# A gated cross-attention layer: values kept on chip, heads packed two to the 128 rows, maximum subtracted by a matmul of its own

## The chip, the core and the metric

The kernel runs on one core of one Trainium2 chip. Five engines work side by side and wait for each other by semaphores: TensorE (PE, matmuls into the eight PSUM banks; its weight loads are listed as PEld), VectorE (DVE), ScalarE (ACT), GpSimd (POOL) and SyncE (SP, which here issues nearly all DMAs). The metric is the device time of one execution in microseconds (us), median of several runs.

## What is computed

`x` is 4 batches of 512 rows of 256; `ctx_512` is 4 batches of 512 rows of 128. There are H = 16 heads of D = 16.

```python
q, k, v    = heads(ln(x) @ Wq + bq), heads(ln(x) @ Wk + bk), heads(ln(x) @ Wv + bv)
y          = softmax(causal(q k^T / 4)) v
qc, kc, vc = heads(ln(x) @ Wcq + bcq), heads(ctx @ Wck + bck), heads(ctx @ Wcv + bcv)
y          = y + softmax(qc kc^T / 4) vc
x          = x + tanh(g_xattn) * (y @ Wp + bp)
x          = x + tanh(g_ffn) * ffn(ln(x))      # 8 experts, the best 2 of each row
```

## The kernel before

The work has three stages, one after the other.

**Projections.** For each of the B = 4 batches: `x` is loaded (`load_x`, L346), DVE takes its statistics (L591 to L600) and, with a reciprocal root from POOL (L453), normalises it into `xn` (`normalise_x`, L607). PE transposes `xn` and the context (`turn`, L801, L805) and multiplies them by the weights as sums of half-precision high and low parts (L829, eight tiles for queries and keys of both attentions; L836, four tiles for the values). ACT writes a tile's high part (L531), DVE its low part (L619) into `pj_out`, and the values into `v_out` (L628). SP stores both to DRAM (`store`, L309 and L314): sixteen DMAs of 128 KB and four of 512 KB a batch, in order. ACT may not overwrite `pj_out` before the stores of the batch before have landed. `x` of batch b+2 is asked for behind the stores of batch b on SP's queue.

**Attention.** A step is a group of four heads of one batch; there are 4 steps a batch, 16 in all. `load_group` (L323, L326) brings a group's queries, keys and values from DRAM by nine DMAs: `q_st` and `k_st` hold rows 0 to 63 with high and low parts in four combinations of 16 rows, and `v_st` the values, each head in 32 columns whose later ones are 1, so that the product with the values also gives the row sums. Rows 64 to 127 are constants that POOL writes once, when its last root of the projections is done (L464, L466): zeros for the queries, ones for the keys. A head's (negated) row maximum lies in row 127 of the queries, so the score matmul over 128 rows (L972) subtracts it by itself. It gets there so: PE computes all scores once in the other orientation over rows 0 to 95 (`scores_for_max`, L857 and L862; for the causal ones a 128x128 matmul of an identity and `future` adds the mask, L859), DVE reduces each tile to its maximum (L677 to L684), PE transposes the maxima (`turn_max`, L883), DVE copies them to `maxrow` (L689), and SP copies `maxrow` to row 127 by two DMAs (`max_rows`, L378). PE waits for these (`s_maxrow`) at the head of a step.

The maximum tiles of later groups are woven into the units of the present step: a step has 8 units (4 key tiles of the causal attention, 4 of the cross attention), and in a unit PE does two score pairs (four heads into PSUM banks 0 to 3), between them and behind them up to six "ring" tiles (maxima, transposes, output projections) through the three PSUM banks 4 to 6, and the product with the values of the unit before (`values`, L934: four heads side by side, each a stationary operand of 128 rows by 32 columns, float32). The tables `FIRST`, `SHARED` and `FINAL` say how many maximum tiles each unit has. A ring tile waits until DVE has freed the bank that was used three tiles before (`s_free`). ACT takes the exponentials of a score pair (L565), POOL sets the upper triangle of a diagonal tile to zero (L485).

Before the first step all 26 maximum tiles of group 0 and the transpose of its maxima run alone; then the 8 maximum tiles of the first unit are issued, and then PE waits for `s_maxrow`. Middle batches run in loops of the engines (`Fori`), the first and the last are written out.

**Experts.** The last stage routes the rows and runs the experts (from L1040 on). The change does not touch it.

The line that waits, and the score matmul, before:

```python
pe.wait_ge(s_maxrow, b * 128 + 32 * (g + 1))
...
last = pe.matmul(bank[:, j, 0:T - q0], k_st[:, g, half, j, kt * P:(kt + 1) * P],
                 q_st[:, g, half, j, q0:T], start=True, stop=True)
```

Of the kernel before, what the change touches and what calls it, by code (L numbers as in the profile page):

```python
# [19 lines left out]
def flamingo_layer(nc, x, ctx_512, g_xattn, g_ffn, Wk, bk, Wq, bq, Wv, bv, Wck, bck, Wcq, bcq,  # L20
# [30 lines left out]
    proj_dram = nc.dram_tensor("proj_dram", [B, 2, G, 2, 64, 2, T], F16).ap()  # L51
    v_dram = nc.dram_tensor("v_dram", [B, P, 2 * TT, H * 32], F32).ap()
# [11 lines left out]
    with ExitStack() as whole:  # L64
# [52 lines left out]
        s_projout = sem("s_projout")  # L117
        s_vout = sem("s_vout")
# [9 lines left out]
        def max_tiles(g):  # L128

            return [("cross", j, q, g) for j in range(4) for q in range(TT)] + \  # L130
                   [("self3", j, 0, g) for j in range(4)] + [("self02", j, 0, g) for j in range(4)] + \
                   [("self1", 0, 0, g), ("self1", 2, 0, g)]
# [82 lines left out]
        s_zeroed = sem("s_zeroed")  # L215
# [9 lines left out]
        s_maxrow = sem("s_maxrow")  # L225
# [19 lines left out]
        LOADS = 9  # L245

        with ExitStack() as phase:
# [21 lines left out]
            pj_out = view([P, NPT, 2, T], F16)  # L269
            v_out = view([P, TT, 2, H, 32], F32)  # L270
# [10 lines left out]
            q_st = sb("q_st", [P, G, 2, 4, T], F16)  # L281
            k_st = sb("k_st", [P, G, 2, 4, T], F16)
            v_st = sb("v_st", [P, G, 2, TT, 4 * 32], F32)
# [4 lines left out]
            maxrow = sb("maxrow", [8, T], F16)  # L288
# [27 lines left out]
            @block.sync  # L316
            def _(sp):
                def load_group(b, g):

                    for half in range(2):  # L320
                        for rep in range(2):
                            for dst, which, r in ((q_st, 0, 32 * half + 16 * rep), (k_st, 1, 32 * rep + 16 * half)):
                                sp.dma_start(dst[r:r + 16, g].rearrange("d w j n -> d (w j) n"),  # L323
                                             proj_dram[b, which, g, :, :, half, :].rearrange(
                                                 "w (j d) n -> d (w j) n", d=D)).then_inc(s_stack[g], 16)
                    sp.dma_start(v_st[:, g].rearrange("p a t e -> p (a t) e"),  # L326
                                 v_dram[b, :, :, g * 128:(g + 1) * 128]).then_inc(s_stack[g], 16)
# [5 lines left out]
                for w, at, k in ((Wv, CV, KT), (Wp, CP, KT), (Wck, CCK, 1), (Wcv, CCV, 1)):  # L333
                    sp.dma_start(wf[:, at:at + k, :], w.rearrange("(k p) n -> p k n", p=P)).then_inc(s_load, 16)
                for n, v in enumerate((bq, bk, bcq, bck)):
# [1228 lines left out]
```

## Time and profile before

| what | value |
|---|---|
| median of 3 runs (lowest to highest) | 728.99 us (728.87 to 729.74) |
| the profiled execution: its own time | 723.46 us |
| its span | 721.7 us |
| mean granted TensorE clock | 0.907 |
| PE busy, share of the span | 570.7 us, 79% |
| DVE busy | 536.7 us, 74% |
| ACT busy | 360.1 us, 50% |
| POOL busy | 249.0 us, 34% |
| DMA moved | 78.43 MB, 109 GB/s mean |

The span is from the first to the last instruction; the execution's own time has 1.8 us around it. A busy share is over the whole span, and the three stages have different limits, so the table says little by itself. A PE matmul's end is modelled: what a matmul costs PE is read from the distance between two starts.

### The profile page before, as it was taken

How to read it: one execution, taken by the hardware profiler on the slowest of the kernel's cores; microseconds unless marked ns; L12 is line 12 of the kernel's file. 1: busy time of each engine (PE TensorE's matmuls, PEld its weight loads, DVE VectorE, ACT ScalarE, POOL GpSimd, SP SyncE). 2: the span in 40 equal slices, each digit the busy share in tenths (PEclk: the TensorE clock that was granted, in tenths of full speed). 3: DMA queues.
4: the chain of work that ended last, by engine and by line, in shares of the span. 5: the costliest groups of instructions: out<-in, count | busy, mean ns of one | idle time of the engine just before them, and what ended most of it. 6: DMA issues, size and time to landing. Idle time of an engine off the chain costs nothing. (4 is left out here: it accounts for less than half of the span.)

```text
span 721.7 us, 13813 instructions
## 1 busy us (share of the span) xinstructions
PE 570.7 (79%) x4739; PEld 311.8 (43%) x4739; DVE 536.7 (74%) x1044; ACT 360.1 (50%) x519; POOL 249.0 (34%) x263
## 2 busy tenths in 40 slices
PE   4975388299999999999999999988411779899850
PEld 2543242044443444444344444432211768788740
DVE  4869869199999898998989998931588556656617
ACT  4422030167576566666666656678150455656530
POOL 4006500022322130211122112342184577888820
PEclk9998596599999999999999999999655799999985
DMA  7889499817635764566446763200250122222229
GB/s 171 234 271 210 146 198 226 139 38 111 97 79 61 106 102 81 67 89 88 99 76 88 117 73 104 60 2 30 72 190 1 59 75 75 78 81 79 80 92 301
DMA packets 77321, 78.43 MB, mean 109 GB/s; under 512 B 9376, under 2 KB 64160, under 8 KB 77280
## 3 DMA queue, kind: packets, MB, share of 16 engines
q1 hardware_dynamic: 73536, 67.67, 45.9%
q0 software_dynamic: 3744, 10.23, 4.5%
q8 instruction: 24, 0.39, 0.2%
q14 instruction: 17, 0.14, 0.1%
HBM read 50.08 MB, written 26.08 MB: 106 GB/s over the span
## 5 line engine op out<-in xcount | busy, mean ns | idle before, releaser
L565 ACT ACTIVATE arena<-bank 128x1024 f32<-128x1024 f32 (+3 forms) x256 | 211.0, 865 | 162.6 <-PE bank L972 159.9
L677 DVE TENSOR_REDUCE negmax<-bank 128x1 f32<-128x512 f32 x256 | 161.9, 681 | 25.4 <-PE bank L862 24.4
L972 PE MATMUL bank<-q_st,k_st 128*128 128x512 f16 (+3 forms) x512 | 131.8, 342 | 15.8 <-DMA q_st<-maxrow 13.2
L934 PE MATMUL bank<-arena,v_st 128*32 128x512 f32 (+3 forms) x1024 | 115.9, 524 | 1.1 <-ACT arena L565 0.7
L862 PE MATMUL bank<-k_st,q_st 96*128 96x512 f16 x256 | 93.7, 396 | 6.3 <-DVE x2t L720 1.8
L484 POOL TENSOR_TENSOR pool_tick<-half_neg 128x1 f32<-128x1 f32 x64 | 13.3, 207 | 245.3 <-ACT arena L565 245.3
L972 PEld LDWEIGHTS bank<-q_st,k_st 128*128 128x128 f16 x512 | 45.6, 98 | 54.4 <-ACT arena L565 14.2
L857 PE MATMUL bank<-k_st,q_st 96*128 96x512 f16 (+3 forms) x256 | 66.4, 311 | 2.5 <-DVE negmax L677 2.5
L1395 DVE TENSOR_TENSOR h_lo<-h,h_hi 128x512 f16<-128x512 f32 x39 | 27.0, 693 | 47.3 <-ACT h_hi L1218 47.3
L1184 POOL DMA_INDIRECT ys_dram<-y_sb,target x39 | 52.2, 1338 | 24.0 <-ACT y_sb L1225 14.8
L1499 PE MATMUL bank<-xt,w_slot 128*128 128x128 f16 x936 | 59.9, 221 | 0.0
L862 PEld LDWEIGHTS bank<-k_st,q_st 96*128 96x128 f16 x256 | 24.0, 97 | 77.1 <-DVE negmax L677 41.3
L1173 POOL DMA_INDIRECT xs<-x_dram,source x39 | 51.7, 1326 | 14.9 <-issue 9.4
L1499 PEld LDWEIGHTS bank<-xt,w_slot 128*128 128x128 f16 x936 | 54.9, 99 | 0.5
L859 PE MATMUL bank<-future,ident_bf 128*128 128x128 bf16 x256 | 54.0, 225 | 0.0
L1512 PE MATMUL bank<-w_slot,h_hi 128*128 128x256 f16 x312 | 53.2, 273 | 0.9 <-DVE h_lo L1395 0.9
L1390 DVE COPY w_slot<-arena 128x4096 f16 x39 | 48.0, 1233 | 3.4 <-issue 2.5
L857 PEld LDWEIGHTS bank<-k_st,q_st 96*128 96x128 f16 x256 | 24.8, 98 | 47.8 <-DVE negmax L682 12.4
L1512 PE MATMUL bank<-w_slot,h_lo 128*128 128x256 f16 x156 | 42.5, 273 | 0.0
L679 DVE TENSOR_REDUCE negmax<-bank 128x1 f32<-128x512 f32 x64 | 40.7, 681 | 1.7 <-PE bank L859 1.5
L1210 ACT ACTIVATE xt<-bank 128x512 f16<-128x512 f16 x39 | 23.2, 595 | 36.1 <-PE bank L1485 35.7
L485 POOL TENSOR_SCALAR_AFFINE_SELECT arena<-arena 128x512 f32<-128x512 f32 x64 | 41.0, 641 | 0.0
(196 smaller groups left out, 898.6 us busy)
## 6 DMA issues: line engine op xcount, KB each, us to landing
proj_dram<-arena SPq DMA_DIRECT2D x64, 128.0 KB, 3.5
v_dram<-arena SPq DMA_DIRECT2D x16, 512.0 KB, 4.2
q_st<-proj_dram SPq DMA_DIRECT2D x64, 128.0 KB, 5.4
k_st<-proj_dram SPq DMA_DIRECT2D x64, 128.0 KB, 6.0
v_st<-v_dram SPq DMA_DIRECT2D x16, 512.0 KB, 8.9
w_early<-in_L_ffn_w_dram SPq DMA_DIRECT2D x8, 512.0 KB, 3.9
w_in<-in_L_ffn_w_dram SPq DMA_DIRECT2D x8, 512.0 KB, 4.0
arena<-ys_dram SPq DMA_DIRECT2D x8, 512.0 KB, 7.4
```

The lines of the kernel that those rows point to most:

```text
L565: act.activation(probs[:, u % 4, 2 * pair:2 * pair + 2, 0:n], bank[:, 2 * pair:2 * pair + 2, 0:n], ACT.Exp).then_inc(s_exp, 1)
L677: ins = dve.tensor_reduce(negmax[:, par, q, 4 + a:5 + a], bk_, X, ALU.max, negate=True)
L857: pe.matmul(bk_[:, to:to + width], q_st[0:96, slot, 0, j, q * P:(q + 1) * P], k_st[0:96, slot, 0, j, 0:width], start=True, stop=False)
L859: return pe.matmul(bk_[:, to + width - P:to + width], ident_bf[:], future[:], start=False, stop=True)
L862: return pe.matmul(bk_, q_st[0:96, slot, 1, a, q * P:(q + 1) * P], k_st[0:96, slot, 1, a, :], start=True, stop=True)
L934: last = pe.matmul(bank[32 * j:32 * j + 32, SUM_BANK, q0:T], v_st[:, slot, half, kt, 32 * j:32 * j + 32], probs[:, kt, j, 0:T - q0], start ...
L972: last = pe.matmul(bank[:, j, 0:T - q0], k_st[:, g, half, j, kt * P:(kt + 1) * P], q_st[:, g, half, j, q0:T], start=True, stop=True)
L1173: pool.indirect_dma_start(xs[:, s % RB, :], None, x2_dram[:, :], bass.IndirectOffsetOnAxis(ap=source[:, s:s + 1], axis=0)).then_inc(s_xs[s ...
L1184: pool.indirect_dma_start(ys_dram[:, :], bass.IndirectOffsetOnAxis(ap=target[:, s:s + 1], axis=0), y_sb[:, s % YB, :], None).then_inc(s_yo ...
L1390: dve.tensor_copy(w_slot[:, n].rearrange("p a l n -> p (a l n)"), we[:, bass.ds(e, 1)].rearrange("p e a l n -> p (e a l n)")).then_inc(s_w ...
L1499: last = pe.matmul(bank[:, 2 + par, m * P:(m + 1) * P], w_slot[:, n, 0, w, at:at + P], xt[:, par, 2 * a + k, :], start=(k == 0 and w == 0 ...
L1512: last = pe.matmul(bank[:, 4 + par, 0:C], h[:, par, m, :], w_slot[:, n, 1, w, m * C:(m + 1) * C], start=(m == 0 and h is h_hi and w == 0), ...
```

## The change

Values: DVE writes them straight into `v_all`, an array for all batches that stays in SBUF, a head in 17 columns (16 values and a 1); `values` takes 32 columns from a head's first one on. `v_dram`, its stores and its loads are gone.

Queries and keys: a head now has 64 rows (16 dimensions by 4 combinations of high and low), heads 0 and 2 of a group in rows 0 to 63, heads 1 and 3 in rows 64 to 127. The two DRAM arrays have this order; a batch is stored by 12 DMAs of 256 KB (the keys twice) in pieces of 1 KB, `pj_out` has two halves used in turn, and a group is loaded by 2 DMAs of 512 KB, 4 KB to a partition. The rows of `Wp` are permuted to the new order of heads by four DMAs in place of one. All maximum tiles and scores multiply over the 64 rows of their head. The mask matmul stays at 128 rows. The cross maxima are ordered so that heads alternate.

Maximum: `maxrow` is an array with room for two steps; DVE copies the transposed maxima twice, to rows 64 to 71 and to rows 0 to 7, and a further matmul for each head and unit, with `pick` (zeros and a row of ones for each head, made by POOL at the start) over the same 64 rows, adds them to the scores. The DMAs to row 127, the constant rows of `q_st` and `k_st` and their memsets are gone, and PE waits for DVE's copy.

Loops of PE, DVE, ACT, POOL and SP over the middle batches are written out.

```diff
@@ SP
                 for n in range(NPT):
                     sp.wait_ge(s_pjlo, b * NPJ + n + 1)
-                    for half in range(2):
-                        sp.dma_start(
-                            proj_dram[b, n // KT % 2, n % KT * 2 + half, n // KT // 2].rearrange("r l n -> r (l n)"),
-                            pj_out[64 * half:64 * half + 64, n].rearrange("p l n -> p (l n)")).then_inc(s_projout, 16)
-                for t in range(TT):
-                    sp.wait_ge(s_pjlo, b * NPJ + NPT + t + 1)
-                    sp.dma_start(v_dram[b, :, t::TT], v_out[:, t].rearrange("p a h e -> p a (h e)")).then_inc(s_vout, 16)
+                    w, j = n // KT // 2, n % KT
+                    if n // KT % 2 == 0:
+                        sp.dma_start(q_dram[b, :, :, :, :, w, j].rearrange("g h d l n -> (g h d) l n"),
+                                     pj_out[:, b % 2 * NPT + n]).then_inc(s_projout[b], 16)
+                    else:
+                        for again in range(2):
+                            sp.dma_start(k_dram[b, :, :, :, again, :, w, j].rearrange("g h d l n -> (g h d) l n"),
+                                         pj_out[:, b % 2 * NPT + n]).then_inc(s_projout[b], 16)
...
-                    for half in range(2):
-                        for rep in range(2):
-                            for dst, which, r in ((q_st, 0, 32 * half + 16 * rep), (k_st, 1, 32 * rep + 16 * half)):
-                                sp.dma_start(dst[r:r + 16, g].rearrange("d w j n -> d (w j) n"),
-                                             proj_dram[b, which, g, :, :, half, :].rearrange(
-                                                 "w (j d) n -> d (w j) n", d=D)).then_inc(s_stack[g], 16)
-                    sp.dma_start(v_st[:, g].rearrange("p a t e -> p (a t) e"),
-                                 v_dram[b, :, :, g * 128:(g + 1) * 128]).then_inc(s_stack[g], 16)
+                    sp.dma_start(q_st[:, g].rearrange("p w j n -> p (w j n)"),
+                                 q_dram[b, g].rearrange("h d l w j n -> (h d l) (w j n)").unsqueeze(1).broadcast_to(
+                                     [P // 2, 2, 4 * T])).then_inc(s_stack[g], 16)
+                    sp.dma_start(k_st[:, g].rearrange("p w j n -> p (w j n)"),
+                                 k_dram[b, g].rearrange("h d r l w j n -> (h d r l) (w j n)")).then_inc(s_stack[g], 16)
...
-                for b in range(1, B - 1):
-                    projections(b)
-                    if b + 2 < B:
-                        load_x(b + 2)
-
-                    sp.wait_ge(s_projout, 32 * NPT * (b + 1))
-                    sp.wait_ge(s_vout, 16 * TT * (b + 1))
-                    load_group(0, b - 1)
+                projections(1)
+                load_x(3)
+                sp.wait_ge(s_projout[0], 16 * NST)
+                for g in range(2):
+                    load_group(0, g)
+                projections(2)
+                for g in range(2, G):
+                    load_group(0, g)
                 store(sp, B - 1)
@@ POOL
-                pool.memset(v_out[:], 1.0).then_inc(s_consts, 1)
+                pool.memset(rows_of_v[:, :, D:H * VW:VW], 1.0).then_inc(s_consts, 1)
+                pool.memset(rows_of_v[:, :, H * VW:], 0.0).then_inc(s_consts, 1)
+                pool.memset(pick[:], 0.0).then_inc(s_consts, 1)
+                pool.memset(maxrow[:], 0.0).then_inc(s_consts, 1)
...
+                for h in range(2):
+                    pool.affine_select(out=pick[:], in_=pick[:], compare_op=ALU.not_equal, fill=1.0,
+                                       pattern=[[-1, 8], [0, P]], base=-64 * h, channel_multiplier=1).then_inc(s_consts, 1)
...
-                pool.memset(k_st[64:128], 1.0).then_inc(s_zeroed, 1)
-                pool.wait_ge(s_zeroed, 1)
-                pool.memset(q_st[64:128].bitcast(F32), 0.0).then_inc(s_zeroed, 1)
@@ DVE
-                        wait(dve, s_maxrow, (b * G + a) * 32)
-                        ins = dve.tensor_copy(maxrow[:], bank[0:8, at, :])
+                        dve.tensor_copy(maxrow[64:72, a % 2, :], bank[0:8, at, :])
+                        ins = dve.tensor_copy(maxrow[0:8, a % 2, :], bank[0:8, at, :])
@@ PE
                     def own(j, q, to, width):
-                        pe.matmul(bk_[:, to:to + width], q_st[0:96, slot, 0, j, q * P:(q + 1) * P],
-                                  k_st[0:96, slot, 0, j, 0:width], start=True, stop=False)
+                        pe.matmul(bk_[:, to:to + width], q_st[rows_of(j), slot, 0, j // 2, q * P:(q + 1) * P],
+                                  k_st[rows_of(j), slot, 0, j // 2, 0:width], start=True, stop=False)
                         return pe.matmul(bk_[:, to + width - P:to + width], ident_bf[:], future[:], start=False, stop=True)
...
-                        pe.wait_ge(s_maxrow, b * 128 + 32 * (g + 1))
+                        pe.wait_ge(s_free, max_ring + 1)
...
-                                    for j in (2 * piece, 2 * piece + 1):
-                                        last = pe.matmul(bank[:, j, 0:T - q0], k_st[:, g, half, j, kt * P:(kt + 1) * P],
-                                                         q_st[:, g, half, j, q0:T], start=True, stop=True)
+                                    pair = (2 * piece, 2 * piece + 1)
+                                    for j in pair:
+                                        pe.matmul(bank[:, j, 0:T - q0], k_st[rows_of(j), g, half, piece, kt * P:(kt + 1) * P],
+                                                  q_st[rows_of(j), g, half, piece, q0:T], start=True, stop=False)
+                                    for j in pair:
+                                        last = pe.matmul(bank[:, j, 0:T - q0], pick[rows_of(j), 4 * half + j, :],
+                                                         maxrow[rows_of(j), g % 2, q0:T], start=False, stop=True)
```

## Rows read from the trace of the kernel before

**Rows 1.** The page: PE's busy tenths in 40 slices of 18 us each.

```profile
PE   4975388299999999999999999988411779899850
```

**Rows 2.** Busy time by stretch: us, engines in us (instructions), granted clock, DMA share, GB/s.

```profile
0.00:105.00 105.00, 67.19 (x360) 39.14 (x360) 74.85 (x123) 32.72 (x50) 32.87 (x20) 0.87 0.81 199
123.00:140.00 17.00, 3.64 (x7) 0.67 (x8) 4.89 (x9) 0.00 (x0) 0.00 (x0) 0.51 1.17 163
144.30:237.50 93.20, 91.75 (x669) 38.07 (x668) 87.50 (x167) 60.30 (x77) 23.63 (x37) 1.00 0.48 76
237.50:330.80 93.30, 91.10 (x693) 40.47 (x696) 85.25 (x172) 57.91 (x74) 18.22 (x35) 1.00 0.59 86
424.00:518.20 94.20, 81.98 (x607) 35.05 (x606) 55.23 (x116) 57.72 (x74) 25.70 (x38) 0.96 0.23 50
```

**Rows 3.** Timeline of ACT and DVE: first L531 of each batch; start and length in us.

```profile
16.05 0.69 ACT L531 ACTIVATE arena<-bank,bias_col 128x512 f16<-128x512 f32 x1 [0.33 <-PE bank L829]
32.24 0.69 ACT L531 ACTIVATE arena<-bank,bias_col 128x512 f16<-128x512 f32 x1 [1.23 <-DMA proj_dram<-arena]
53.43 0.69 ACT L531 ACTIVATE arena<-bank,bias_col 128x512 f16<-128x512 f32 x1 [0.91 <-PE bank L829]
91.81 0.69 ACT L531 ACTIVATE arena<-bank,bias_col 128x512 f16<-128x512 f32 x1 [1.96 <-PE bank L829]
```

**Rows 4.** Timeline of DVE and POOL, 25 to 83 us.

```profile
25.17 1.37 DVE L607 TENSOR_SCALAR arena<-arena,mean_var,rstd 128x256 f32<-128x256 f32 x4
41.07 1.41 DVE L591 BATCH_NORM_STATS2 stats<-arena 128x6 f32<-128x256 f32 x4 [3.87 <-DMA arena<-in_x_dram]
61.83 13.75 POOL L464 MEMSET k_st<- 64x16384 f16 x1
62.59 20.78 DVE L607 TENSOR_SCALAR arena<-arena,mean_var,rstd 128x256 f32<-128x256 f32 x4
```

**Rows 5.** Timeline of SP's queue and DVE at the start.

```profile
10.05 0.43 SPq L341 DMA_DIRECT2D g_in<-in_g_ffn_dram  x1
14.14 0.17 DVE L642 TENSOR_SCALAR bias_col<-bias_col 128x4 f32<-128x4 f32 x1 [2.95 <-DMA g_in<-in_g_ffn_dram]
```

**Rows 6.** Timeline of DVE, SP's queue and PE around the first step's start.

```profile
122.43 0.68 DVE L689 CAST maxrow<-bank 8x512 f16<-8x512 f32 x1 [0.78 <-PE bank L883]
123.04 4.85 DVE L677 TENSOR_REDUCE negmax<-bank 128x1 f32<-128x512 f32 x8
127.00 3.25 SPq L378 DMA_DIRECT2D q_st<-maxrow  x2
139.95 1.89 PE L972 MATMUL bank<-q_st,k_st 128*128 128x512 f16 x4 [13.20 <-DMA q_st<-maxrow]
```

**Rows 7.** The page, costliest groups: busy us, mean ns, idle before and its releaser.

```profile
L972 PE MATMUL bank<-q_st,k_st 128*128 128x512 f16 (+3 forms) x512 | 131.8, 342 | 15.8 <-DMA q_st<-maxrow 13.2
```

**Rows 8.** Timeline of PE in a middle batch, around a float32 value product.

```profile
305.24 0.22 PE L859 MATMUL bank<-future,ident_bf 128*128 128x128 bf16 x1
305.30 0.27 PE L857 MATMUL bank<-k_st,q_st 96*128 96x256 f16 x1
...
305.58 0.22 PE L859 MATMUL bank<-future,ident_bf 128*128 128x128 bf16 x1
305.73 1.06 PE L934 MATMUL bank<-arena,v_st 128*32 128x512 f32 x8
306.72 0.39 PE L862 MATMUL bank<-k_st,q_st 96*128 96x512 f16 x1
306.95 0.49 PE L972 MATMUL bank<-q_st,k_st 128*128 128x384 f16 x2
```

**Rows 9.** The same, around a transpose of maxima with 8 stationary columns.

```profile
313.18 0.64 PE L934 MATMUL bank<-arena,v_st 128*32 128x256 f32 x8
313.75 0.60 PE L883 MATMUL bank<-ident,negmax 128*8 128x128 f32 x4
314.19 0.59 PE L972 MATMUL bank<-q_st,k_st 128*128 128x512 f16 x2
```

More of the change, by code:

```diff
@@ L116, in flamingo_layer @@
         s_pjlo = sem("s_pjlo")
-        s_projout = sem("s_projout")
-        s_vout = sem("s_vout")
+        s_projout = [sem(f"s_projout{b}") for b in range(B)]
         NM = 26
@@ L401, in batch @@
                                 load_group(b, G - 1)
-                        if not (last and g == G - 1):
-                            max_rows((g + 1) % G, ring_index(b, n + place(g, first, last, "turn_max", g + 1))[0])
                         n += sum(len(tiles) for tiles in units)
@@ L428, in _ @@
                 batch(0, True, False)
-                with sp.Fori(1, B - 1) as b:
+                for b in range(1, B - 1):
                     batch(b, False, False)
@@ L505, in _ @@
                 batch(0, True, False)
-                with pool.Fori(1, B - 1) as b:
+                for b in range(1, B - 1):
                     batch(b, False, False)
@@ L539, in _ @@
                 projected(0)
-                with act.Fori(1, B) as b:
+                for b in range(1, B):
                     turned_high(b)
@@ L546, in _ @@
                 act.wait_ge(s_pjlo, B * NPJ)
-                act.wait_ge(s_projout, 32 * NPT * B)
-                act.wait_ge(s_vout, 16 * TT * B)
+                for b in range(B - 2, B):
+                    act.wait_ge(s_projout[b], 16 * NST)
                 def out_of_bank(b, g, half, last=False):
@@ L580, in _ @@
                 batch(0, True, False)
-                with act.Fori(1, B - 1) as b:
+                for b in range(1, B - 1):
                     batch(b, False, False)
@@ L653, in _ @@
                 projections(0)
-                with dve.Fori(1, B - 1) as b:
+                for b in range(1, B - 1):
                     projections(b)
@@ L774, in _ @@
                     consume(0, None, tile, (n, RING_BANK + n % RING), 0)
-                LINKS = [G + 2 * (G - 1), G * 3 + 4]
-                batch(0, True, False, 0)
-                with dve.Fori(1, B - 1) as b:
-                    batch(b, False, False, b * LINKS[1] + (LINKS[0] - LINKS[1]))
-                at = (B - 1) * LINKS[1] + LINKS[0] - LINKS[1]
+                at, n = batch(0, True, False, 0)
+                for b in range(1, B - 1):
+                    at, n = batch(b, False, False, at)
                 at, n = batch(B - 1, False, True, at)
@@ L843, in _ @@
                 projections(0, False)
-                with pe.Fori(1, B - 1) as b:
+                for b in range(1, B - 1):
                     projections(b, False)
@@ L933, in values, with batch @@
                     for j in range(4):
+                        h = head(slot, j) * VW
                         last = pe.matmul(bank[32 * j:32 * j + 32, SUM_BANK, q0:T],
-                                         v_st[:, slot, half, kt, 32 * j:32 * j + 32],
+                                         v_all[:, b if g >= 0 else b - 1, half, kt, h:h + 32],
                                          probs[:, kt, j, 0:T - q0], start=(kt == 0), stop=(kt == 3))
                     last.then_inc(s_pv, 1)
-                def batch(b, first, last_batch):
+                def batch(b, first, last_batch, max_ring):
                     n = 0
@@ L942, in batch @@
                         units = step_tiles(g, first, last_batch)
+                        next_ring = ring_index(b, n + place(g, first, last_batch, "turn_max", g + 1))[0] \
+                            if not (last_batch and g == G - 1) else None
                         def ring_tiles(tiles, n):
@@ L983, in _ @@
                     tile_of(0, n, RING_BANK + n % RING, tile)
-                batch(0, True, False)
-                with pe.Fori(1, B - 1) as b:
-                    batch(b, False, False)
-                n = batch(B - 1, False, True)
+                n, max_ring = batch(0, True, False, NM)
+                for b in range(1, B - 1):
+                    n, max_ring = batch(b, False, False, max_ring)
+                n, _ = batch(B - 1, False, True, max_ring)
                 values(B - 1, G - 1, 7)
```

90 lines of the change are left out of this document (46 added, 44 removed).

## The prediction

> **What bounds the kernel now.** I read PE's slices on the page first [rows 1]: 9 tenths in nearly all from 144 to 490 us, the attention stage, and ahead of it two holes, at 54 to 90 and at 126 to 144. The last slices are the experts, which the change does not touch. Then I read busy time by stretch [rows 2]: the projections end at 105 us, maxima alone follow until 123, then come 17 us in which DVE works 4.9 us and DMA all the time, then batches of 93.3 us each, in which PE is busy 91.1 and DVE 85.3 of 93.3, ACT 57.9 only. So the stage is bound by PE with DVE close behind, through a ring of three banks in which each waits for the other; work added to PE there counts nearly in full, work taken from PE soon meets DVE. The last batch (424 to 518) has less DVE work (55.2) and is PE's and ACT's. The projections, on the other hand, are bound by waits. The sum therefore has two terms of opposite sign: what goes from the holes, and what the new matmul shapes add to PE.
>
> **The start.** DVE's L642 and ACT's weights wait for all early loads; the last is issued at 10.05 and landed at 14.14 [rows 5]. `Wp` in four DMAs instead of one puts three more issues of 0.43 us and a little between them ahead of it: +1.4 us. POOL's first work changes from one memset of 4096 columns to four smaller ones and two selects over 1024 columns; the bounds are 0 and +1 us on the first root, and I take 0, as L642 waits later than that anyhow.
>
> **Projections.** A batch begins with its first L531: 16.05, 32.24, 53.43, 91.81 [rows 3]. The first distance is 16.2 and still has part of a 1.23 us wait for the stores of the batch before, which two halves of `pj_out` remove; I take 15.8. The second is 21.2: `x` landed late (3.87 us of idle before L591 [rows 4]), since its load stands behind 20 store issues. Now there are 12, and 3 MB in place of 4 a batch, so I take 15.8 again. The third is 38.4: POOL's two memsets of rows 64 to 127 begin at 61.83 (the first alone takes 13.75), and four L607 of DVE that take 1.37 us elsewhere take 20.78 beside them, from 62.59 to 83.4 [rows 4]. That is 19.4 us on the path, as PE's transposes wait for `xn`. The memsets are gone. So the fourth batch begins at 16.05 + 1.4 + 3 x 15.8 = 64.9 instead of 91.81: **-26.9 us**. If stores in 1 KB pieces turn out slow, or `x` is still late, each period costs up to the second's 21.2: 3 x 5.4 = +16 at worst. The last batch takes 13.2 us from its first L531 to its end, so no period gets much below that: 3 x 2.6 = -8 at best.
>
> **The hole before the first step.** The first `maxrow` is made at 122.43, its DMAs are issued only at 127.00, behind 18 group loads, and PE stands still 13.20 us, until 139.95 [rows 6]. In that stretch DMA is fully busy at only 163 GB/s [rows 2]. In the new kernel the order is the same (8 maximum tiles, then the wait), but the wait is for DVE's copies. PE would be ready at 126.75, when the copy is long done; the second copy delays the ring by 0.6 us. **-12.6 us**. Loads for group 0 are then issued after batch 1's stores, well ahead. In later steps PE shows no wait on that DMA (13.2 is all of it over the whole run [rows 7]), so there nothing is gained; nor did PE wait for group loads there, so their shrinking from 1.5 to 1 MB and 9 to 2 issues gives nothing more. Values on chip: DVE's L628 writes the same elements, and PE reads the same 32 columns. Zero either way. Writing out the loops: the first batch, written out already, took as long (93.2) as the looped one (93.3) [rows 2]; zero. Front together **-39.5**, between -23 and -47.
>
> **PE in the attention stage, three items.**
> (1) The further matmuls. There are 16 x 32 = 512 of them, over 13,312 columns a step, 213,000 in all. A 512-column matmul in half precision starts the next 0.22 us later (306.72 to 306.95 [rows 8]), 0.42 ns a column. Were they alone, they would cost 90 us. But a head has only 64 rows now: heads 0 and 1 of a pair stand in different halves of the array and write different banks. That two such run at once no row here shows. The nearest is the value product: eight matmuls of 512 columns, four 32-column tiles side by side, in 0.99 us (305.73 to 306.72), where eight one after another would take at least 8 x 0.22 = 1.73. Tiles do overlap there. If halves do as well, a pair of scores takes one matmul's time and so does a pair of maxima: together what the two score matmuls cost before. Bounds 0 and +90; I take 0, by that row.
> (2) Changes of tile shape. The step from a 128-column mask matmul to a full one takes 0.06 us (305.24 to 305.30), that to a value product 0.15 (305.58 to 305.73) [rows 8]: 0.09 more on the way in, and about as much on the way out (0.99 for 512 columns against 0.57 for 256 [rows 9] leaves 0.15 beside the columns). Today only value products change the shape: 253 times from the first step on. Now scores and maxima are 64 rows high, while masks, transposes and output projections stay full. From PE's program order I count 772: 240 masks each entered from a half (240) and left into one (193), transposes 77, projections and routing 9. So 519 more. If each costs what a value product's does: 519 x 0.09 = **+46.7 us**. The lower bound is 0: it could be the float32 product or the column split that costs this, and not shape as such. In favour of that lower end, the transpose of maxima has 8 stationary columns and goes to the full score matmul in 0.44 us for four, 0.11 each as any transpose, with nothing on top [rows 9]. The upper bound is 0.15 each (+78), if two halves with two weight loads drain longer. I take 0.09, the only change of shape with a cost in the trace, and nearest in kind to a change between halves and full.
> The Trainium skill, "TensorEngine Tiling (Array Packing)", Tiling Modes, says that changing the mode, not just the tile, drains TensorE, while tiles of one mode work independently; by it item 2 stands at its full 46.7; by the 8-column transpose it would be zero.
> (3) Neighbouring cross-maximum tiles of opposite halves can overlap: 57 such neighbours from the first step on, 0.216 each: **-12.3**. It cannot be more than that, for each tile still needs its bank.
> PE together **+34.4**.
>
> **DVE.** 15 further copies of 0.6 us (8 x L677 take 4.85 us, so starts lie 0.6 apart [rows 6]) make 9.0; DVE has some slack now and gets more as PE slows, so I count half: **+4.5**. Bounds 0 and 9.
>
> **Sum.** -26.9 - 12.6 + 34.4 + 4.5 = -0.6 us. Against the profiled execution's own 723.46 (its span of 721.7 and 1.8 around it) that is 722.9; the median shown is 728.99, 5.5 above the profiled one, so I forecast 728.4 in medians. A difference under 0.2% (1.5 us) is about what a measurement of this kernel can't tell from none. This case by itself holds 713 to 750: two terms of 40 us nearly cancel, each known to some 10.
>
> **Rivals.**
> A, faster: changing to or from halves costs nothing. Then PE loses 12.3 and becomes lighter than DVE; the stage goes down only to DVE: -12.3 + 4.5 = -7.8, with the front 729.0 - 39.5 - 7.8 = 681.7 us. For it: the 8-column transpose [rows 9]. Against: the value products' 0.09.
> B, slower: halves do not overlap. The place is the score pair of each unit. With the rest near zero, it decides as soon as a fifth of the 90 us of further matmuls stays uncovered. Without overlap: 90 + 46.7 + 4.5 - 39.5 = +101.7, 831 us; if at the same time shape changes are free, +55, 784. For it: no row shows two halves at once, and each head pair now needs four weight loads for two. Against: the overlap of the value products.
> C: the front gives only half, because stores in 1 KB pieces or late `x` keep the period at 21: -39.5 + 16 = -23.5, hence 729.0 - 23.5 + 38.9 = 744 us. DMA's share of 0.81 in the projections [rows 2] speaks for it, 1 MB less a batch against it.
>
> **Chances.** Forecast 0.47, A 0.29, B 0.14 (0.09 of it at 831, 0.05 at 784), C 0.10. Faster by over 0.2%: A 0.29, and 0.18 of the forecast's case, whose centre is near no change: 0.47. Within: 0.07. Slower: 0.22 of the forecast's, B and C: 0.46. With both signs open, the forecast's own range is 713 to 750; the range that leaves out only B at 831 and the tail of A is 676 to 784.
>
> **What would show it.** First L531 of the fourth batch near 65; first L972 near 100 with no DMA ahead of it. Steady batches near 103 us if shape changes cost 0.09 (0.15 from an L859 to the next L857, not 0.06), near 91 if they are free, near 120 or more if the halves do not overlap; two score matmuls of a pair would then start 0.22 apart, and otherwise under 0.01 to 0.05 apart. Wrong would be the whole if the batches keep 93.3 while halves drain, or if DVE's copies hold up the ring.

## The result and the profile after

| | before | after |
|---|---|---|
| median (lowest to highest) | 728.93 us (725.96 to 729.74), 4 runs | 736.14 us (734.47 to 736.68), 4 runs |
| profiled execution, its own time | 723.46 us | 736.16 us |
| span | 721.7 us | 734.4 us |

The ratio is 1.0111, 95% interval [1.0065, 1.0156]: 1% slower. The forecast was 728.4 us, no change or slightly faster. The range of 676 to 784 us held the time; the sign of the forecast was wrong. One of the ten executions of experiment 3 (740.07 us) fell in a slower state of the chip and is left out of its numbers.

The first L538 of each batch in ACT's timeline after (L531 in [rows 3]):

```profile
16.51 0.69 ACT L538 ACTIVATE arena<-bank,bias_col 128x512 f16<-128x512 f32 x1 [0.55 <-PE bank L831]
...
32.43 0.69 ACT L538 ACTIVATE arena<-bank,bias_col 128x512 f16<-128x512 f32 x1 [0.83 <-PE bank L831]
...
48.34 0.69 ACT L538 ACTIVATE arena<-bank,bias_col 128x512 f16<-128x512 f32 x1 [0.83 <-PE bank L831]
...
64.25 0.69 ACT L538 ACTIVATE arena<-bank,bias_col 128x512 f16<-128x512 f32 x1 [0.83 <-PE bank L831]
```

Every period is 15.9 us, and none of these waits ends on a DMA. Around the first step, the timeline of all engines shows DVE's two copies, the eight tiles of the first unit, and the first scores and exponential:

```profile
97.94 0.68 DVE L692 CAST maxrow<-bank 8x512 f16<-8x512 f32 x1 [1.20 <-PE bank L885]
98.64 0.68 DVE L693 CAST maxrow<-bank 8x512 f16<-8x512 f32 x1
99.25 4.85 DVE L681 TENSOR_REDUCE negmax<-bank 128x1 f32<-128x512 f32 x8
...
102.37 1.02 PE L980 MATMUL bank<-q_st,k_st 64*128 64x512 f16 x2
...
103.94 1.94 ACT L572 ACTIVATE arena<-bank 128x1024 f32<-128x1024 f32 x2 [31.23 <-PE bank L983]
```

From the first copy to the first exponential it is 6.0 us. Before it was 18.7 us, of which PE stood still for 13.20 [rows 6].

Busy time by stretch after, columns as in [rows 2]: the stretch around the first score, the first batch, two middle ones and the last:

```profile
98.00:104.00 6.00, 5.07 (x15) 1.09 (x14) 5.99 (x10) 0.06 (x1) 0.00 (x0) 0.50 0.00 0
107.30:215.80 108.50, 105.05 (x796) 37.94 (x795) 92.37 (x171) 61.28 (x76) 23.29 (x37) 0.99 0.13 46
215.80:322.40 106.60, 102.61 (x818) 39.01 (x816) 89.11 (x176) 58.40 (x73) 18.14 (x35) 1.00 0.16 55
322.40:429.00 106.60, 102.63 (x821) 39.03 (x819) 89.12 (x176) 58.40 (x73) 18.14 (x35) 1.00 0.18 60
429.00:529.00 100.00, 87.74 (x728) 33.55 (x726) 57.16 (x119) 58.11 (x74) 25.81 (x37) 0.98 0.12 42
```

A steady batch went from 93.3 to 106.6 us and PE in it from 91.1 to 102.6; DVE, with four more copies, from 85.3 to 89.1. The attention got 48 us longer, more than the front gave.

PE's timeline says of what. The shape of a matmul is here the part of the array that it uses: 64 rows by 128 columns for scores, maxima and maximum tiles, 128x128 for masks and transposes, 128x32 for value products. Behind the end of a mask come scores and maxima, then masks again:

```profile
287.21 0.23 PE L861 MATMUL bank<-future,ident_bf 128*128 128x128 bf16 x1
287.38 0.39 PE L980 MATMUL bank<-q_st,k_st 64*128 64x512 f16 x2
287.60 0.38 PE L983 MATMUL bank<-maxrow,pick 64*128 64x512 f16 x2
287.82 0.22 PE L859 MATMUL bank<-k_st,q_st 64*128 64x128 f16 x1
287.97 0.23 PE L861 MATMUL bank<-future,ident_bf 128*128 128x128 bf16 x1
288.13 0.33 PE L859 MATMUL bank<-k_st,q_st 64*128 64x384 f16 x1
288.39 0.23 PE L861 MATMUL bank<-future,ident_bf 128*128 128x128 bf16 x1
288.56 0.23 PE L859 MATMUL bank<-k_st,q_st 64*128 64x128 f16 x1
```

Read starts, not lengths. Two scores (L980) and two maxima (L983) of 512 columns take 287.38 to 287.82, that is 0.44 us for four matmuls, 0.22 a pair: two matmuls of a pair run at once (in the records they start 3 to 7 ns apart). But from a mask (L861) to the next 64-row matmul it is 0.16 to 0.17 us, where it was 0.06 [rows 8], and from a 64-row matmul of 128 columns to its mask 0.15. Each mask pays at both of its ends, and whatever the length: over the middle batches the medians from a score of 128, 256, 384 or 512 columns to its mask are 0.149, 0.212, 0.265 and 0.314 us, before 0.060, 0.112, 0.165 and 0.220; from a mask to the next 64-row matmul 0.162, before 0.058 to a full one. The mask followed its score before as well, so it is not the wait of one for the other that costs this. From the first exponential to the last value product PE changes its tile shape 772 times, against 253 before.

### The profile page after: what moved, and what is told of

Same layout as the page of the kernel before. It is cut to its first block and busy times, and to the rows that moved or that the text cites. A ratio compares the mean times of both kernels' runs of the same rounds, so it can differ in the third digit from the quotient of the medians.

```text
span 734.4 us, 13551 instructions
## 1 busy us (share of the span) xinstructions
PE 611.1 (83%) x5251; PEld 304.8 (42%) x5251; DVE 534.8 (73%) x1060; ACT 363.0 (49%) x519; POOL 232.0 (32%) x266
## 5 line engine op out<-in xcount | busy, mean ns | idle before, releaser
L572 ACT ACTIVATE arena<-bank 128x1024 f32<-128x1024 f32 (+3 forms) x256 | 213.3, 865 | 192.4 <-PE bank L983 190.1
L937 PE MATMUL bank<-arena,v_all 128*32 128x512 f32 (+3 forms) x1024 | 116.6, 527 | 1.1 <-POOL arena L491 0.7
L980 PE MATMUL bank<-q_st,k_st 64*128 64x512 f16 (+3 forms) x512 | 108.9, 346 | 2.3 <-ACT arena L572 1.7
L983 PE MATMUL bank<-maxrow,pick 64*128 64x512 f16 (+3 forms) x512 | 106.9, 340 | 0.0
L490 POOL TENSOR_TENSOR pool_tick<-half_neg 128x1 f32<-128x1 f32 x64 | 12.6, 197 | 280.4 <-ACT arena L572 280.4
L864 PE MATMUL bank<-k_st,q_st 64*128 64x512 f16 x256 | 90.1, 399 | 11.8 <-DVE negmax L681 3.3
L859 PE MATMUL bank<-k_st,q_st 64*128 64x512 f16 (+3 forms) x256 | 80.0, 312 | 3.1 <-DVE negmax L681 2.8
L1183 POOL DMA_INDIRECT xs<-x_dram,source x39 | 57.2, 1467 | 14.8 <-issue 9.5
L861 PE MATMUL bank<-future,ident_bf 128*128 128x128 bf16 x256 | 59.8, 233 | 0.0
L864 PEld LDWEIGHTS bank<-k_st,q_st 64*128 64x128 f16 x256 | 22.0, 94 | 83.8 <-DVE negmax L681 48.9
L1194 POOL DMA_INDIRECT ys_dram<-y_sb,target x39 | 49.0, 1257 | 22.5 <-ACT y_sb L1235 13.3
L861 PEld LDWEIGHTS bank<-future,ident_bf 128*128 128x128 bf16 x256 | 24.6, 96 | 52.8 <-issue 44.3
L859 PEld LDWEIGHTS bank<-k_st,q_st 64*128 64x128 f16 x256 | 24.0, 94 | 50.8 <-DVE negmax L686 11.7
```

Of the source, the lines that this page charges most:

```text
L572: act.activation(probs[:, u % 4, 2 * pair:2 * pair + 2, 0:n], bank[:, 2 * pair:2 * pair + 2, 0:n], ACT.Exp).then_inc(s_exp, 1)
L859: pe.matmul(bk_[:, to:to + width], q_st[rows_of(j), slot, 0, j // 2, q * P:(q + 1) * P], k_st[rows_of(j), slot, 0, j // 2, 0:width], start ...
L861: return pe.matmul(bk_[:, to + width - P:to + width], ident_bf[:], future[:], start=False, stop=True)
L864: return pe.matmul(bk_, q_st[rows_of(a), slot, 1, a // 2, q * P:(q + 1) * P], k_st[rows_of(a), slot, 1, a // 2, :], start=True, stop=True)
L937: last = pe.matmul(bank[32 * j:32 * j + 32, SUM_BANK, q0:T], v_all[:, b if g >= 0 else b - 1, half, kt, h:h + 32], probs[:, kt, j, 0:T - q ...
L980: pe.matmul(bank[:, j, 0:T - q0], k_st[rows_of(j), g, half, piece, kt * P:(kt + 1) * P], q_st[rows_of(j), g, half, piece, q0:T], start=Tru ...
```

## The experiments

Each was timed against the kernel before on the same chip; the median of that was 726 to 727 us each time. "Attention" is the time from the first exponential (L572) to the experts' first statistics in the profiled execution: 377.1 us before, 425.1 after.

**1. Fewer changes of shape, same matmuls.** In `own`, the score parts of a tile first, then their masks:

```diff
...
-                        own(a, 0, 0, P)
-                        return own(a, 2, P, 3 * P)
+                        return own((a, 0, 0, P), (a, 2, P, 3 * P))
...
```

> The changed kernel; in a causal maximum tile with two blocks both score matmuls come first and then both mask matmuls, so that a tile changes shape twice instead of four times. Same matmuls, same columns. Theory (each change of tile shape costs about 0.098 us of PE and the batches are PE's): 180 changes fewer from the first step on and 12 before it, so -18 to -20 us against 736.1: about 717. Rival 1 (the batches grew because of DVE's second copy and the ring): the count of shape changes does not matter, 733 to 736. Rival 2 (it is the 64-row matmul itself that is slower): also 733 to 736.

716.96 us (716.07 to 719.15), ratio 0.9869 [0.9831, 0.9907]. 180 changes fewer (592), attention 407.0, that is -18.1 us: 0.101 us a change. Changes of shape lie on the path in full.

**2. The mask in halves as well.** Two arrays hold identity and `future` in 64-row halves (eight copies of DVE at the start), and the mask becomes two matmuls over the head's own 64 rows, of 128 and of 64 columns:

```diff
...
-                        return pe.matmul(bk_[:, to + width - P:to + width], ident_bf[:], future[:], start=False, stop=True)
+                        at = to + width - P
+                        pe.matmul(bk_[:, at:at + P], half_id[rows_of(j), 0, :], half_future[rows_of(j), 0, :],
+                                  start=False, stop=False)
+                        return pe.matmul(bk_[:, at + 64:at + P], half_id[rows_of(j), 1, :], half_future[rows_of(j), 1, 64:P],
+                                         start=False, stop=True)
```

> The changed kernel; the causal mask is added by two 64-row matmuls of 128 and 64 columns in the half of the head, instead of one of 128 rows. Theory (shape changes): 433 changes fewer from the first step on, 42 us, against 240 further matmuls of 64 columns at about 0.03 us, 7 us; -35 us, and 2 or 3 more in the stretch before the first step: about 699, unless DVE (89 of 106.6 us a batch) holds it above that. Steady batches near 97 us. Rival 1 (DVE's copies and the ring): no gain, 733 to 740. Rival 2 (64-row matmuls slow): slower than 736, since there are more of them.

689.71 us (688.87 to 692.1), ratio 0.9495 [0.9457, 0.9533]: faster than both kernels. 347 changes, attention 379.2 (-45.9), 10 us better than expected: 425 changes fewer at 0.101 are 43 us, and the 240 further matmuls cost nothing that shows. Its PE timeline, again by starts:

```profile
264.83 0.22 PE L871 MATMUL bank<-half_future,half_id 64*128 64x128 bf16 x1
264.88 0.19 PE L873 MATMUL bank<-half_future,half_id 64*128 64x64 bf16 x1
264.91 0.32 PE L868 MATMUL bank<-k_st,q_st 64*128 64x384 f16 x1
265.00 0.38 PE L993 MATMUL bank<-q_st,k_st 64*128 64x512 f16 x1
265.07 0.22 PE L871 MATMUL bank<-half_future,half_id 64*128 64x128 bf16 x1
```

The two mask matmuls and the next score start within 0.08 us (264.83 to 264.91), where one full mask cost 0.16 and another 0.09 on the way in; and what has one half's rows runs beside what has the other's. The steady batch (same columns as above) is back at 93.7 us:

```profile
197.50:291.20 93.70, 89.53 (x884) 38.52 (x882) 87.20 (x176) 57.69 (x73) 18.13 (x35) 1.00 0.18 63
```

**3. How much of the further matmul is hidden?** All `pick` matmuls left out, so that the exponentials are of scores without their maximum subtracted.

> The changed kernel without the 512 matmuls that add the maxima: the exponentials are taken of unshifted scores. Theory (a pair of them costs one matmul's time, 44 us in sum, and PE sets the batches): -44 less what DVE takes over (it is busy 89 of 106.6 us a batch, so the batch can go down to some 96): -34 to -42, about 698. Rival (they ran in time that PE waited anyway): 0 to -8, 728 to 736.

724.91 us (722.34 to 732.81, 9 runs), ratio 1.0009 [0.9972, 1.0046], attention 411.0: only -14.1. A batch:

```profile
211.61:313.02 101.41, 93.84 (x690) 33.40 (x688) 88.78 (x176) 57.84 (x73) 18.22 (x35) 1.00 0.17 58
```

PE lost 8.8 us of busy time in this batch and the batch 5.2; PE now idles 7.6 us in it. My expectation failed. Work taken from PE soon meets DVE, as the prediction's first paragraph has it: the waits of PE in this batch all end on DVE. That masks pay in full because they stand in the units that PE bounds is my reading of the difference; no run separates it.

**4. Order of the halves.** Score and maximum of one head, then of the other, instead of both scores first:

```diff
-                                    for j in pair:
                                         last = pe.matmul(bank[:, j, 0:T - q0], pick[rows_of(j), 4 * half + j, :],
```

> The changed kernel; of a pair the first head's score and maximum matmul come first, then the second head's, so that only the first head's maximum matmul and the second head's score can run side by side. Same matmuls. Theory (halves overlap, starts 3 ns apart, and PE sets the batches): a pair takes three matmul times instead of two, 106,500 columns more in sequence at 0.42 ns, +44 us: 775 to 781. Rival (the overlap in the trace is only in the profile's starts, and matmuls share the array's time anyway): no change, 734 to 740.

737.13 us (736.15 to 739.16), ratio 1.0155 [1.012, 1.019]; attention 426.7, the batch again 106.6. The rival's time came, but not for the rival's reason. The timeline shows the same grouping as before the edit, although the program has the order score, maximum, score, maximum:

```profile
302.87 0.39 PE L980 MATMUL bank<-q_st,k_st 64*128 64x512 f16 x2
303.10 0.38 PE L982 MATMUL bank<-maxrow,pick 64*128 64x512 f16 x2
303.32 0.38 PE L864 MATMUL bank<-k_st,q_st 64*128 64x512 f16 x1
303.32 0.58 PE L980 MATMUL bank<-q_st,k_st 64*128 64x512 f16 x2
```

Single records: scores at 302.874 and 302.881, maxima at 303.101 and 303.107. The second head's score starts 0.22 us ahead of a maximum that stands before it in the program. So both orders of issue ran alike. That the halves do not overlap (the prediction's rival B, and the reason of this rival, by which only the starts lie together) is excluded by the time, not by the starts alone: with masks in halves a steady batch has 128 further matmuls of 53,248 columns, 22 us at 0.42 ns a column, and lasts 93.7 us where it was 93.3 without them.

**5. What DVE's copies of the maxima cost.** First one more, to rows 96 to 103:

```diff
                         dve.tensor_copy(maxrow[64:72, a % 2, :], bank[0:8, at, :])
+                        dve.tensor_copy(maxrow[96:104, a % 2, :], bank[0:8, at, :])
```

> The changed kernel with one further copy of the transposed maxima on DVE (16 in all, 0.6 us each, 9.6 us; its rows meet zeros). Theory (each counts half, as the forecast took it): +4 to +6 against 736.1. Rival 1 (DVE's time in the ring counts in full): +9 to +10, about 746. Rival 2 (PE alone sets the batches since it became slower): 0 to +1.

750.58 us (744.01 to 752.72), ratio 1.0301 [1.0244, 1.0358]; attention 436.5, +11.4, and the steady batch 109.35 (+2.75 for four copies, which is more than 4 x 0.6). So I took it that the second copy costs as much, and gave it to ScalarE, which copies it in SBUF, from `maxrow`'s rows 0 to 7:

```diff
+                    act.wait_ge(s_free, ring + 1)
+                    act.activation(maxrow[64:72, a % 2, :], maxrow[0:8, a % 2, :], ACT.Copy).then_inc(s_second, 1)
...
-                        dve.tensor_copy(maxrow[64:72, a % 2, :], bank[0:8, at, :])
```

> The changed kernel with the second copy of each row of maxima (to partitions 64 to 71) made by ScalarE out of SBUF, behind VectorE's copy, instead of by VectorE; nothing else differs. Each of the 16 VectorE copies took 0.6 us, and a third copy cost 11.4 us in all. Theory, VectorE's queue counts in full: attention falls from 425 us by 9 to 11 us, time about 726 us. Rival, the added copy hurt only because VectorE was made late by the other one (half counted): a gain of 5 us or less, 731 us or more. A second rival: ScalarE's copy holds back its exponentials and the step's first score, and nothing is gained: 735 to 740 us.

736.35 us (733.64 to 737.21), ratio 1.012 [1.0078, 1.0163], steady batch 106.58: nothing gained there, and only 2.0 us in the attention as a whole (423.1). ACT's timeline in it, and DVE's behind it, show why:

```profile
248.19 0.63 ACT L567 ACTIVATE maxrow<-maxrow 8x512 f16<-8x512 f16 x1 [2.03 <-DVE maxrow L704]
248.84 1.94 ACT L579 ACTIVATE arena<-bank 128x1024 f32<-128x1024 f32 x2
```

```profile
247.49 0.67 DVE L704 CAST maxrow<-bank 8x512 f16<-8x512 f32 x1
248.11 0.69 DVE L693 TENSOR_REDUCE negmax<-bank 128x1 f32<-128x512 f32 x1
249.13 0.69 DVE L732 CAST x2t<-bank 128x512 f16<-128x512 f32 x1 [0.33 <-PE bank L910]
```

The exponentials begin 1.35 us behind DVE's copy (247.49 to 248.84); in the changed kernel they begin 0.36 behind it (250.97 to 251.33). ACT's copy waits for DVE's, and the exponentials behind it in ACT's queue wait too. Two more kernels separate the copy from its place: one without it (what it leaves out is the subtraction of the maximum for the heads of the second half), one in which ScalarE makes it a unit later.

```diff
+                            if due is not None:
+                                second_copy(*due)
...
-                                second_copy(g + 1, ring_index(b, tiles_before + kinds.index("turn_max"))[0])
+                                due = g + 1, ring_index(b, tiles_before + kinds.index("turn_max"))[0]
```

> The changed kernel without the copies of the maxima to partitions 64 to 71; what is left out is the subtraction of the maximum for the heads of the second half. Same matmuls, 16 VectorE copies fewer. If the copies count in full, as the third copy suggested (11.4 us for 16), the time falls by 9 to 11 us to about 726 us and the steady batch from 106.6 to 104 us. If they count half, as the sum had it: 4 to 5 us, 731 us. If nothing was to be had from them, as the run with ScalarE's copy suggests: 735 us or more, and the third copy's price came from elsewhere.

> The changed kernel with the second copy on ScalarE, as before, but issued one unit later, so that it waits for nothing and no exponential stands behind its wait. If ScalarE's place in the queue ate the gain, this comes within 2 us of the run without the second copy. If the copy itself (0.63 us of ScalarE) is what costs, or if there is no gain to be had, it stays at 735 to 737 us.

Without the copy: 730.82 us (729.8 to 733.19), ratio 1.0063 [1.0042, 1.0084], attention 420.3, steady batch 104.82. With ScalarE a unit later: 733.45 us (729.81 to 734.52), ratio 1.0091 [1.0062, 1.012], attention 420.2, steady batch 104.82:

```profile
213.43:318.25 104.82, 101.76 (x819) 38.78 (x817) 86.38 (x172) 58.45 (x73) 18.22 (x35) 1.00 0.16 56
```

So the 16 second copies cost 4.8 us in the attention (and 0.7 ahead of the first exponential), half of their length of 9.6. DVE's time isn't linear here: the second copy costs half of its length, a third one all of it and more. In the steady batch the place in ScalarE's queue had eaten the gain. In the whole time this is less clean: the later copy's median lies 2.6 us above the run without a copy, more than the 2 expected, and its profiled execution, at 729.81, was the fastest of its four; where those 2.6 us are is open.

**6. The two holes, filled in the kernel before.** The memsets of POOL wait until the last batch is normalised; and SP issues the two DMAs of `maxrow` ahead of the 18 group loads:

```diff
                 pool.wait_ge(s_rstd, B)
+                pool.wait_ge(s_xn, B)
...
+                max_rows(0, NM)
                 for g in range(B - 2, G):
                     load_group(0, g)
-                max_rows(0, NM)
```

> The kernel before; POOL's two memsets of rows 64 to 127 wait until DVE has normalised the last batch, so they lie beside PE's projections. Theory (they held up DVE's four L607 by 19.4 us on the path): the fourth batch begins near 72 instead of 91.81; -19 us by the first maxima, of which the DMA queue may take some back since the last stores and the group loads now meet: 710 to 716. Rival (the period would have been long anyway, for x or the stores): fourth batch begins at 85 or later, 723 to 729.

> The kernel before; on SP's queue the two DMAs of the first maxima stand ahead of the loads of groups 2 and 3 instead of behind them. Theory (the 13.2 us hole is the queue's): the first score begins some 2 to 4 us after the copy of the maxima instead of 17: hole of 13.2 falls to 0 to 3, -10 to -13 us: about 717, if the later loads of groups 2 and 3 are not late for their maxima (then some 5 us come back). Rival (the hop through DMA itself is what takes the time): the hole stays above 8 us, 725 to 729.

> The kernel before with both small edits (memsets after the last batch's normalisation, the first maxima's DMAs ahead of the loads of groups 2 and 3). Theory: the two holes are separate, each edit takes its own part; with the first maxima at 107 instead of 122 and no queue ahead, the first exponential comes near 113 instead of 141 and 5 to 9 us return in the second step, where loads of groups 2 and 3 are late: -21 to -25 us in all, 702 to 708. Rival (both edits gain the same DMA time): about 712 to 715, no better than the memsets' edit alone.

Memsets later: 714.8 us (713.33 to 716.08), ratio 0.9832 [0.9793, 0.987]. The fourth batch begins at 75.76, not near 72. The normalisation takes its 1.37 us again, since the memset now begins behind it. These are rows of two timelines of that kernel, DVE's and POOL's:

```profile
62.12 1.37 DVE L608 TENSOR_SCALAR arena<-arena,mean_var,rstd 128x256 f32<-128x256 f32 x4
```

```profile
63.62 13.75 POOL L465 MEMSET k_st<- 64x16384 f16 x1 [2.32 <-DVE arena L608]
```

The first maximum is reduced at 90.67 instead of 105.75, but the hole grew (17.67 us of PE's idle instead of 13.20), and the first exponential came only 10.6 us sooner. Maxima first: 719.21 us (717.54 to 720.91), ratio 0.9883 [0.9841, 0.9925]. PE starts its first score right behind the eight tiles:

```profile
126.45 1.91 PE L972 MATMUL bank<-q_st,k_st 128*128 128x512 f16 x4
...
127.63 3.66 ACT L565 ACTIVATE arena<-bank 128x1024 f32<-128x1024 f32 x4 [27.10 <-PE bank L972]
```

That is 13.5 us sooner, but the second step starts 31.0 us behind the first instead of 21.9: its group loads are late now, and 9 us go back. Both together: 706.14 us (705.96 to 707.18), ratio 0.9724 [0.9693, 0.9755]. The first exponential is then at 111.85, 29.3 us sooner, and about 20 us of it reach the end. So a good half of what the change gains in front can be had without the new layout.

**7. What is the best version?** To masks in halves: ScalarE's copy in its two places, and the eight tiles that stand ahead of the very first score put behind it.

> The version with masks in halves (689.7 us) with the second copy of each row of maxima on ScalarE, as in the run beside it. If VectorE bounds this version too (its steady batch is 93.7 us with VectorE busy for some 89 of them), the gain is at least that of the same edit on the changed kernel, 9 to 11 us: about 680 us. If TensorE bounds it, 3 us or less: 687 to 690 us.

> The version with masks in halves, with the eight tiles of maxima that PE computes ahead of the very first score put behind it, as in every other step; same work, other order. Theory: the first exponential comes 5 to 6 us sooner (100.6 us becomes 95), but the tiles still have to be reduced by VectorE, which bounds the attention, so that the time moves by 0 to 3 us: 687 to 690 us. Rival, the start of the first step is on the path in full: 684 us.

> The version with masks in halves once more, as it was, so that the two edits of it beside this run can be compared with it on one chip: 689 to 690 us again.

> The version with masks in halves, with the second copy on ScalarE one unit later. The earlier place gave 685.05 us against 689.7 us, all of it in the first and the last batch. If the place mattered: 680 to 683 us, and a steady batch below 93.7 us. If not: 685 us again.

> Masks in halves, second copy on ScalarE one unit later, and no tiles of maxima ahead of the first score; the last gained 0.9 us by itself. If the gains add: 1 us below the run beside it.

| version | median (lowest to highest) | ratio |
|---|---|---|
| masks in halves, again | 689.67 (689.33 to 690.68) | 0.9489 [0.9455, 0.9523] |
| and no tiles ahead | 688.78 (687.96 to 689.29) | 0.9477 [0.9442, 0.9512] |
| and ScalarE's copy at once | 685.05 (684.19 to 685.93) | 0.9431 [0.9396, 0.9466] |
| and ScalarE's copy a unit later | 681.40 (681.03 to 684.42) | 0.9369 [0.9345, 0.9392] |
| later, and no tiles ahead | 684.17 (683.63 to 685.57) | 0.9415 [0.9388, 0.9441] |

ScalarE's copy at once gained 4.6 us, between the two expected ranges, and none of it in the steady batch (93.7 in both). The first exponential came 3.7 us sooner without tiles ahead (97.21 for 100.96), not 5 to 6, and little of it reached the end. With the copy a unit later the steady batch is 91.98 us, below the 93.3 of the kernel before:

```profile
194.66:286.64 91.98, 88.85 (x883) 38.50 (x881) 84.52 (x172) 60.11 (x77) 18.17 (x35) 1.00 0.18 64
```

In the last two rows the gains do not add: without tiles ahead the first exponential comes 2.5 us sooner (97.57 for 100.06), but the experts start at the same time (474.33 for 474.22). The intervals of these two overlap; which is better is open.

## Why the prediction was wrong

The profiled executions split as follows (us; negative is faster):

| part | forecast | measured |
|---|---|---|
| to the first maximum reduced (105.75 to 77.83) | -26.9 | -27.9 |
| maxima of group 0, to the first copy (16.7 to 20.1 long) | 0 | +3.4 |
| copy to first exponential (18.7 to 6.0) | -12.6 | -12.7 |
| attention (377.1 to 425.1) | +38.9 | +48.0 |
| experts (203.5 to 205.4) | 0 | +1.9 |
| span | -0.6 | +12.7 |

The trace of before was an execution 5.5 us under its median, so of the 12.7 us the medians show 7.2. In which part it was the quicker no run shows; not in the steady batches, which last 93.3 us in all four kernels with the old layout.

- **Start and projections: right.** Start +0.5 for +1.4 (16.05 to 16.51), periods 15.9 for 15.8, fourth batch at 64.25 for 64.9. Experiment 6 gives the memsets their share: 15.1 of the 27.9 us, where the prediction had 19.4 on them; the total came out by the other periods. Rival C falls.
- **The hole: right** in size and cause, and experiment 6 shows why it needed the loads to stand well ahead: with `maxrow` put before them they are late for the second step.
- **Missed: the 26 maximum tiles before the first step.** The prediction counted changes "from the first step on". These tiles have 16 masks, 32 changes, on PE at a granted clock of 0.51 (81 to 98 us), that is nearly all at the lower level of 1.2 GHz. +3.4 us; masks in halves leave 2 of the 32 changes and take 3.0 us away (17.1 us), 0.10 a change here too.
- **(1) Further matmuls at 0: right** against the kernel before, four for 0.44 us. Rival B falls.
- **(2) Changes of shape: count right, price a little low.** 772 counted, 772 in the trace. 0.09 was forecast; 0.101 measured by taking 180 away, which makes 52.4 for the 519 instead of 46.7: +5.7. That the price hangs on the shape as such is shown by experiments 1 and 2, so rival A falls. The row that spoke for A, the 8-column transpose [rows 9], is not a change that costs: it goes to a full matmul in 0.109 us, but in the changed kernel to a 64-row one in 0.205, as from a full shape. Why 8 columns of 128 rows count as full, and the value products' 32 do not, no run shows. The Trainium skill says in "TensorEngine Tiling (Array Packing)", Tiling Modes, that the change of mode, not of tile, drains the engine. The trace agrees in so far as a step from one half to the other costs 3 to 7 ns and one between a half and the full array 0.10 us more.
- **(3) Overlapping cross tiles at -12.3: the weakest term.** Only 20 pairs of cross tiles start together in the records (4.3 us at 0.216 each). Many of the others start 0.2 to 0.6 us apart, 0.6 being the pace at which DVE reduces tiles, and 93 cross tiles start within 30 ns of a score, which the prediction did not count. By starts, all scores, further matmuls and cross tiles of a steady batch take 37.7 us, before 39.5: 1.8 less, where -12.3 is 3.1 a batch. And what is taken from PE does not all reach the end (8.8 us gave 5.2, experiment 3), so the saving should not have been counted in full.
- **What the attention's miss of 9.1 us is made of** is known in kind, but not to the microsecond. I put 5.7 to the price, 0.3 to DVE and the remaining 3.1 to (3). By starts a steady batch is 13.3 us longer: 13.1 for its 139 further changes (0.094 each, not 0.101), 0.2 for value products, 1.8 of idle PE (2.2 to 4.0; it is 3.1 in the run without the second copies), less the 1.8 above; that gives the price less and (3) more. The batch that was to take near 103 us took 106.6.
- **DVE at +4.5: right** (4.8), by experiment 5, after the first two readings of it pointed elsewhere.

The steps that failed are thus the price of a change of shape (0.09 for 0.10), the full counting of item (3), and the maxima ahead of the first step that weren't counted at all: 5.7 + 3.1 + 3.4 us, less 1.0 of the start. Against a sum of -0.6 made of two terms near 40, that decides the sign. The +1.9 us of the experts has no part in the change; that stretch was 202.9 to 209.5 us long in the profiled executions of all kernels here.

## What to carry to other kernels

When a matmul is packed into half of the array, look at every full-size matmul that stays between the packed ones: each cost about 0.1 us on its way in and on its way out here, and 240 small masks turned a change that gained 37 us in front into a loss; with the masks packed too, the steady batch was back at its old length. Count such changes over the prologue too: its 32 cost 3 us. A copy moved to an engine with slack must not wait in its queue ahead of work that others need.

## What the runs showed of the hardware beyond that

- The two halves of the array took their matmuls independently, also against the order of the program: the second head's score started at 302.881, ahead of the first head's maximum at 303.101 that stands before it (experiment 4). The Trainium skill, "TensorE: Matmul & The Clock Gate", Part 3, says that matmuls start and end in program order; here two in different halves did not start so, and the measurement decides. Whether matmuls of one half ever pass each other no run here shows.
- Beside POOL's two memsets of SBUF (13.75 and 6.95 us) four normalisations of DVE took 20.78 us, and where the first memset waited for them (2.32 us of its idle end on L608) it took the same 13.75 us and they 1.37 (experiment 6, [rows 4]).
